# Squares of Q and K as two float16 parts in the attention stage of a macaron layer

### What is the reference?

```python
def _feature_map(x, R):                       # x is Q or K, per head of 16
    x = x / math.sqrt(HEAD_DIM)
    proj = jnp.einsum('bhnd,dm->bhnm', x, R)
    sq_norm = jnp.sum(x * x, axis=-1, keepdims=True)
    return jnp.exp(proj - 0.5 * sq_norm)

q_prime, k_prime = _feature_map(q, R), _feature_map(k, R)
kv = jnp.einsum('bhnd,bhne->bhde', k_prime, v)
z = 1.0 / (jnp.sum(q_prime, axis=-1) + 1e-08)
out = jnp.einsum('bhnd,bhde,bhn->bhne', q_prime, kv, z)
...
x = x + 0.5 * ffn(layernorm(x))
x = x + attention(layernorm(x))
x = x + 0.5 * ffn(layernorm(x))
```

### Which lines change?

The squares are written as a sum of two float16 parts. For each block GpSimd writes the high part, `sq_hi = min(qk2, 65504)` rounded to float16, and VectorE the low part, `sq_lo = min(qk2, 65504) - sq_hi`, rounded to float16. `minus_half_head` has a float16 form, and TensorE multiplies by it twice in float16, once for each part, in place of the one float32 product. The four high parts stand behind `add_bo` in GpSimd's step, the four low parts between `oT_lo` and the eviction of V in VectorE's. Both parts lie in buffers that the attention stage does not use otherwise.

```diff
+SQ_MAX = 65504.0
...
+        minus_half_h = sb("minus_half_h", [P, P], F16)
...
-            pool.tensor_scalar(minus_half_head[:, :], same_head[:, :], -0.5, None, ALU.mult).then_inc(s_const, 1)
+            pool.tensor_scalar(minus_half_h[:, :], same_head[:, :], -0.5, None, ALU.mult).then_inc(s_const, 1)
...
                 if r < NBAT:
                     add_bo(n, h, r)
+                if r < NBAT:
+                    for i, c in enumerate(QK_ORDER):
+                        pool.wait_ge(s_qk2, 2 * KD * n + i + 1)
+                        if i == 0 and r >= 1:
+                            pool.wait_ge(s_fps, 2 * KD * n)
+                        pool.sem_inc(s_split_go, 1)
+                        pool.tensor_scalar(sq_hi[:, c, :], qk2[:, c, :], SQ_MAX, None, ALU.min).then_inc(s_sqhi, 1)
                 if 1 <= r <= NBAT:
                     route_rstd(NBAT + n - 1, NBAT // 2 + hb, NBAT + r - 1)
...
                         nc.tensor.matmul(ps[:, 4 + c, :], r_heads[:, :], qk[:, c, :], start=True, stop=False)
-                        pe.wait_ge(s_qk2, 2 * KD * n + QK_ORDER.index(c) + 1)
-                        nc.tensor.matmul(ps[:, 4 + c, :], minus_half_head[:, :], qk2[:, c, :],
+                        pe.wait_ge(s_sqlo, 2 * KD * n + QK_ORDER.index(c) + 1)
+                        nc.tensor.matmul(ps[:, 4 + c, :], minus_half_h[:, :], sq_hi[:, c, :],
+                                         start=False, stop=False)
+                        nc.tensor.matmul(ps[:, 4 + c, :], minus_half_h[:, :], sq_lo[:, c, :],
                                          start=False, stop=True).then_inc(s_fps, 1)
...
                 if early:
+                    for i, c in enumerate(QK_ORDER):
+                        dve.wait_ge(s_sqhi, 2 * KD * n + i + 1)
+                        nc.vector.scalar_tensor_tensor(out=sq_lo[:, c, :], in0=qk2[:, c, :], scalar=SQ_MAX,
+                                                       in1=sq_hi[:, c, :], op0=ALU.min,
+                                                       op1=ALU.subtract).then_inc(s_sqlo, 1)
+                if early:
                     dve.wait_ge(s_vps, n + 1)
```

More of the change, by code:

```diff
@@ L154, in macaron_kernel @@
         qk2 = in_arena(0, 2 * KD)
+        sq_hi = xs[:, :, :].rearrange("p s d -> p (s d)").bitcast(F16)[:, 0:2 * KD * SEQ].rearrange(
+            "p (k t) -> p k t", k=2 * KD)
+        sq_lo = y_rows[0][:, :, :].rearrange("p s d -> p (s d)").bitcast(F16)[:, 0:2 * KD * SEQ].rearrange(
+            "p (k t) -> p k t", k=2 * KD)
         kf = in_arena(2 * KD, KD)
@@ L278, in macaron_kernel @@
         s_qk2 = sem("s_qk2")
+        s_sqhi = sem("s_sqhi")
+        s_sqlo = sem("s_sqlo")
         s_vps = sem("s_vps")
```

### What did one profiled run look like?

One profiled execution on the slowest core, in us unless ns is written; L12 is line 12 of the kernel. 1 busy time (PEld: TensorE's weight loads), 2 busy tenths in 40 slices (PEclk: granted clock), 3 DMA queues, 4 the chain that ended last, 5 costly groups with the idle time before them and its releaser, 6 DMA issues.

```text
span 821.1 us, 15467 instructions
## 1 busy us (share of the span) xinstructions
PE 728.9 (89%) x5695; PEld 544.0 (66%) x5695; DVE 516.3 (63%) x1166; ACT 367.8 (45%) x591; POOL 286.3 (35%) x253
## 2 busy tenths in 40 slices
PE   3557799999999998999999999987899999999994
PEld 2442588787777875567557665763587787777873
DVE  4890567757766753366668666744567757766751
ACT  3740545633744550434453354332535633744550
POOL 3377233352343232302143134314132352343232
PEclk9559899999999999999999999998999999999998
DMA  9972993332433003511120110011332341433000
GB/s 306 344 243 104 325 347 137 123 137 79 138 104 107 20 9 132 176 37 43 53 78 14 51 51 32 27 37 42 117 98 104 114 143 51 137 113 115 8 1 0
DMA packets 63657, 88.21 MB, mean 107 GB/s; under 512 B 5485, under 2 KB 56049, under 8 KB 63416
## 3 DMA queue, kind: packets, MB, share of 16 engines
q1 hardware_dynamic: 56696, 74.05, 27.3%
q0 software_dynamic: 6912, 13.51, 4.8%
HBM read 59.20 MB, written 38.04 MB: 118 GB/s over the span
## 4 chain that ended last, share of the span: by engine, by line
PE 56%; DVE 18%; issue 10%; POOL 6%; ACT 5%; DMA 3%; SPq 0%; POOLq 0%; DVEq 0%; ACTq 0%
PE ps L865 18%; PE ps L879 17%; PE ps L884 9%; PE ps L773 6%; POOL routed L526 3%; DVE w_lo L1178 3%; DVE xs L1163 2%; DVE r_st L1027 2%; DVE arena L1192 1%; PE ps L984 1%; PE ps L982 1%; ACT r_xn_both L622 1%; ACT rows_first L745 1%; DVE arena L1290 1%; ACT r_xn_both L678 1%
## 5 line engine op out<-in xcount | busy, mean ns | idle before, releaser
L678 ACT ACTIVATE arena<-ps,b_cols 128x640 f16<-128x640 f32 x128 | 101.7, 794 | 197.8 <-PE ps L865 118.0
L1192 DVE TENSOR_TENSOR arena<-r_xn_both,arena 128x640 f16<-128x640 f32 x128 | 123.6, 980 | 67.5 <-ACT r_xn_both L678 67.5
L865 PE MATMUL ps<-xT_hi,w_hi 128*128 128x320 f16 x512 | 111.4, 299 | 0.3 <-DVE xT_lo L1186 0.3
L865 PE MATMUL ps<-xT_hi,w_lo 128*128 128x320 f16 x512 | 111.4, 299 | 0.0
L865 PE MATMUL ps<-xT_lo,w_hi 128*128 128x320 f16 x512 | 111.4, 299 | 0.0
L678 ACT ACTIVATE r_xn_both<-ps,b_cols 128x640 f32<-128x640 f32 x128 | 101.1, 790 | 0.0
L879 PE MATMUL ps<-w_hi,arena 128*128 128x256 f16 x640 | 83.1, 273 | 15.6 <-DVE w_lo L1178 13.0
L551 POOL DMA_INDIRECT out_dram<-y_rows,y_idx x40 | 41.2, 1029 | 152.7 <-DVE y_rows L1207 129.5
L551 POOL DMA_INDIRECT x_rows<-y_rows,y_idx x40 | 41.1, 1027 | 152.5 <-DVE y_rows L1207 129.8
L541 POOL TENSOR_SCALAR w_hi<-w_sb 128x1024 f16<-128x1024 f32 x32 | 88.6, 2799 | 0.3
L1201 DVE SCALAR_TENSOR_TENSOR y_b<-ps,b_sb 128x256 f32<-128x256 f32 x80 | 34.0, 425 | 78.8 <-PE ps L884 78.8
(11 more groups left out here) (157 smaller groups left out, 1278.0 us busy)
## 6 DMA issues: line engine op xcount, KB each, us to landing
w_sb<-in_L_ffn_w_dram SPq DMA_DIRECT2D x32, 1024.0 KB, 6.2
routed<-filler SPq DMA_DIRECT2D x2, 5200.0 KB, 29.4
xe<-routed SPq DMA_DIRECT2D x14, 650.0 KB, 4.2
rows_first<-in_L_attn_x_dram SPq DMA_DIRECT2D x8, 512.0 KB, 8.0
out_dram<-rows SPq DMA_DIRECT2D x8, 512.0 KB, 3.1
x<-x_rows SPq DMA_DIRECT2D x7, 512.0 KB, 4.5
b_sb<-in_L_ffn_b_dram SPq DMA_DIRECT2D x1, 1024.0 KB
xe<-routed SPq DMA_DIRECT2D x2, 390.0 KB, 3.5
```

Of the source, the lines that this page charges most:

```text
L678: nc.scalar.activation(dst.rearrange("p (a t) -> p a t", a=2), ps[:, b:b + 2, 0:HALF], ACT.Relu, scale=H_SCALE / W_SCALE, bias=b1_cols[:, ...
L865: mm = nc.tensor.matmul(ps[:, b + a, 0:HALF], w_part[:, k, m * P:(m + 1) * P], x_part[:, k, a * HALF:(a + 1) * HALF], start=(k == 0 and i ...
L1192: nc.vector.tensor_tensor(hT_lo[:, m, :], h_full[:, m % 2, :], hT_hi[:, m, :], ALU.subtract).then_inc(s_hlo, 1)
```

### How long did it take before?

| | before |
|---|---|
| time, median of 3 runs | 822.49 us (821.98 to 824.91) |
| span of the profiled execution | 821.1 us |
| TensorE busy in the span | 728.9 us, 89% |
| VectorE busy | 516.3 us, 63% |
| ScalarE busy | 367.8 us, 45% |
| GpSimd busy | 286.3 us, 35% |
| mean granted TensorE clock, share of full | 0.962 |

### What was expected?

The prediction took a chain through VectorE's index arithmetic, GpSimd and VectorE's residual rows as the bound. Six batches losing 47 to 59 us, batch 1 4 to 6 and batch 0 almost nothing gave 58 us more: 880 us, range 864 to 900.

### Faster or slower?

Change in run time: +6.7%.

The changed kernel took 878.01 us (median of 4 runs, 875.72 to 880.85) beside 823.39 us of the kernel before (4 runs): a ratio of 1.067, 95% interval 1.064 to 1.070. The span of the profiled execution is 877.0 us where it was 821.1, so 55.9 us more.

The account below looks back on a forecast made before the run.

Parts of the forecast that it names:

- the chain go through GpSimd and the residual rows: Attention stage, steady batches: GpSimd's conversions delay VectorE's residual rows from 449.23 to about 457.0 us, 7.8 us more, six times.
- The conversion of 128x512: GpSimd's high part, float32 to float16: estimated at 1.4 us, from 2.80 us for 128x1024; four take 5.6 us.
- Batch 1, without scatters ahead: Attention stage, batch 1: no scatter stands ahead of GpSimd's conversions, so it loses 4 to 6 us.
- batch 0: Attention stage, batch 0: it was given a loss of next to nothing.
- if the two engines exclude each other so for the low parts too, three of these add some 2 us: VectorE's low parts beside GpSimd's conversions, held as the shift was beside the bias addition: 9.8 us a batch, not 7.8.
- the sum of 58 us: Whole kernel: loss taken from 51 to 65 us, of which six steady batches give 47 to 59.
- The saving of TensorE: Products of the squares, float16 for float32 (24.3 us against 32.7): 8.4 us saved over eight batches, off the chain.

### Why was the prediction right?

The main cause of the loss is that the four float16 conversions of a batch stand in series on GpSimd, behind its scatters and its bias addition, and that VectorE, in its own program order, can't write the residual rows before them. The time from the index arithmetic to these rows grew by 47.8 us over the stage, of 56.5 us in all. With four more conversions on GpSimd that time grew by another 5.8 us a step and the kernel took 923.8 us in place of 878.0. With the conversions on GpSimd as in the change, but nothing waiting for them on VectorE, that time was 59.3 us, as before the change; with the conversions moved to ScalarE the kernel took 845.6 us.

- The prediction had the chain go through GpSimd and the residual rows, and the rows start some 7.8 us later in each of six steps, 47 us in all. That held: 7.6 to 7.8 us were measured in five steps and 9.1 in the sixth, 47.8 together. The conversion of 128x512 was estimated at 1.40 us, half of a 128x1024 one, and took 1.46.
- Batch 1, without scatters ahead, was to lose 4 to 6 us and batch 0 next to nothing. That held too: the first residual rows, behind both, came 5.7 us later, and VectorE's first write of `kv`, behind batch 0, 0.2 us later.
- The step that missed was "if the two engines exclude each other so for the low parts too, three of these add some 2 us", a case that was weighed in by taking 58 us between 51 and 65. VectorE's low part did get slower beside a conversion, 1.09 us against 0.69 alone, but the conversions kept their pace (5.85 us for four, and 1.47 us for one with VectorE idle), so nothing was added to the chain. The term is 0 where up to 12 us were allowed.
- What was left out is that TensorE idles in the new wait, and that the granted clock of a step fell from 1.00 to between 0.86 and 0.92. The stretch where TensorE is on the chain took 3.0 us more over the stage. Of its second to sixth steps, the three whose transposes ran at 1.00 grew by less than 0.1 us and the two at 0.79 by 1.2 us each. That a term allowed too much and another was missing brought the sum of 58 us close to the measured 55; this is luck. On the terms that held alone it would have been 51 to 53.
- The saving of TensorE was named as 8.4 us and off the chain. Off the chain it was, but its size was wrong: the float16 pair took 30.7 us against 32.7, as it ran at a lower clock, and for the same reason the untouched float32 projection beside it rose from 32.7 to 41.1 us. With dummy products filling TensorE's wait, a float16 product took 379 ns and a piece of the projection 592 ns (medians), as products of these shapes did before the change. TensorE is busy 11.5 us longer than before.
- What the prediction did not ask is what stays when GpSimd is spared. With ScalarE making the high parts the kernel is still 23.5 us slower than before. There ScalarE's added operations end some 2 us later than the squares did, and the last of VectorE's low parts, which waits for them, is held for 2.76 us by GpSimd's bias addition, with the V eviction behind it: some 2 us a step. How much of this is due to the low parts alone was not measured, nor how the rest of the 23.5 us divides between the clock and the order of VectorE.

### What carries over to other kernels?

An engine that is busy a third of the time can still be the one that everything waits for: before giving it work, ask what stands ahead of the new work in its program order and what stands behind it on the engine that reads the result. Cut a loop at two or three instructions on its chain and compare the stretches between them before and after; the totals of a run can hide that one stretch gained what another lost. A saving on an engine with time to spare is worth nothing at the end, and a new idle stretch can take even that saving back through the clock.

### What did the runs show of the hardware?

GpSimd's bias addition, which reads two tensors of 128x1024 float32 in 2.34 us, held VectorE instructions with two inputs from on-chip memory to its end: a shift of 128x4 took 2.22 and 2.30 us beside it, 0.15 to 0.17 without, and a low part of 128x512 took 2.76 us in place of 0.69. GpSimd's conversion, which reads one tensor, only slowed the low part, to 1.09 us, and was not slowed itself; no run separates whether the number of its inputs makes the difference. The Trainium skill's "GPSIMD Engine Reference", section "Specifications", says that GpSimd shares its interfaces to this memory with VectorE, in contention with instructions that have two inputs from it; these durations agree.

TensorE's granted clock fell not only in the wait for the low parts but also after another stretch with little work. In one step of the changed kernel it was 0.57 over 4 us after 4 us in which TensorE was busy for 1.9. In the run whose wait of 8 us was filled with dummy products it stayed at 1.00 there, and 0.71 was granted over 4 us earlier in the step, after 4 us in which TensorE was busy for 0.9. The mean clock of that step rose from 0.87 to 0.95 and the kernel took 883.9 us in place of 878.0: the wait became no shorter, and the stretch with TensorE on the chain became 6.1 us longer over the stage.
